# Router choices of three pairs placed into the last chain's waits, four links of that chain made otherwise, residual sums on GpSimd, and all orders laid anew

**Profiler page.** How to read it: one execution, slowest core, us unless ns; L and a number is a source line. 1 busy time by engine, 2 the same in 40 slices (tenths; PEclk the granted TensorE clock), 3 DMA queues, 4 the chain that set the end, 5 groups by cost and what they waited for, 6 DMA issues and landing times.

```text
span 685.4 us, 14720 instructions; the slowest of 8 cores (678.1 to 685.4 us)
## 1 busy us (share of the span) xinstructions
PE 468.7 (68%) x3717; PEld 275.1 (40%) x3717; DVE 517.8 (76%) x2505; ACT 432.7 (63%) x1194; POOL 162.3 (24%) x194
## 2 busy tenths in 40 slices
...
## 3 DMA queue, kind: packets, MB, share of 16 engines
...
...
## 4 chain that ended last, share of the span: by engine, by line
PE 31%; ACT 25%; issue 20%; DVE 19%; POOL 2%; DMA 1%; ACTq 1%; DVEq 0%; POOLq 0%; SPq 0%
DVE w_s L2003 7%; DVE m L1998 5%; PE ps_s L756 3%; ACT e_s L1410 3%; ACT squared L1485 3%; PE ps_s L873 3%; ACT w_s L1400 2%; PE ps_s L765 2%; PE ps_y L784 2%; PE ps_y L890 2%; ACT w_s L1397 2%; PE ps_vx L1067 1%; ACT w_s L1417 1%; POOL hp L1585 1%; ACT e L1294 1%
## 5 line engine op out<-in xcount | busy, mean ns | idle before, releaser
L2003 DVE MATCH_REPLACE8 w_s<-m,w_s 128x188 f32<-128x188 f32 x672 | 220.4, 336 | 0.0
L1998 DVE MAX8 m<-w_s 128x8 f32<-128x188 f32 x576 | 169.4, 340 | 0.0
L1590 POOL TENSOR_TENSOR e_s<-e_s,w_s 128x564 f32<-128x564 f32 x32 | 44.2, 1380 | 211.9 <-ACT w_s L1417 211.8
L1585 POOL TENSOR_TENSOR hp<-hrg 128x376 f32<-128x376 f32 (+1 forms) x80 | 65.1, 829 | 75.6 <-ACT hrg L1332 65.9
L873 PE MATMUL ps_s<-hn1T,pack_up 128*128 128x376 f32 (+1 forms) x160 | 62.0, 477 | 5.7 <-ACT hrg L1332 4.1
L1053 PE MATMUL ps_u<-pack_tok,e_s 128*128 128x128 f32 x64 | 24.1, 377 | 60.7 <-POOL e_s L1590 49.4
L1294 ACT ACTIVATE e<-ps_s 128x752 f32<-128x752 f32 x64 | 51.1, 798 | 18.6 <-PE ps_y L788 14.7
L1417 ACT ACTIVATE w_s<-w_s,nmax 128x188 f32<-128x188 f32 x96 | 36.6, 447 | 38.6 <-DVE w_s L2003 38.6
L1425 ACT COPY pt<-ps_u 128x380 f32<-128x380 f32 x64 | 30.1, 471 | 42.3 <-PE ps_u L1055 42.0
L1067 PE MATMUL ps_vx<-pt,vp 128*32 128x188 f32 (+2 forms) x384 | 38.6, 355 | 20.9 <-ACT pt L1425 20.7
L1330 ACT ACTIVATE hrg<-ps_s,pack_down 128x376 f32<-128x376 f32 (+1 forms) x80 | 41.6, 520 | 17.1 <-PE ps_s L874 15.6
...
## 6 DMA issues: line engine op xcount, KB each, us to landing
...
hsum<-in_rows SPq DMA_DIRECT2D x1, 2.5 KB
```

What stands on the lines that cost most here:

```text
L1585: pool.tensor_tensor(hp[:, e % RING, c], hr[:, e % RING, c], hg[:, e % RING, c], ALU.mult).then_inc(*pool_f.step(f"hp{e}"))
L1590: pool.tensor_tensor(e_s[:, k], e_s[:, k], w_s[:, k], ALU.subtract).then_inc(*pool_t.step(f"kept{k}"))
L1998: dve.max(m8[:, k, t, :], w_s[:, k, t, :]).then_inc(*dve_t.step(f"k{k}r{r}m{t}"))
L2003: dve.match_replace(w_s[:, k, t, :], m8[:, k, t, :], w_s[:, k, t, :], NEG)\
```

**Timings so far.**

| | before |
| --- | --- |
| time, median of 3 runs (lowest to highest) | 686.12 us (685.75 to 686.65) |
| profiled execution | 686.91 us, span of its slowest core 685.4 us |
| busy VectorE / TensorE / ScalarE / GpSimd | 517.8 / 468.7 / 432.7 / 162.3 us |
| VectorE busy, 565.0 to 649.3 us | 83.61 of 84.30 us |
| end of the last top-k step | 649.3 us |
| one matmul of the projection's bias (two in the chain), as placed on the chain of waits | 0.66 and 0.68 us |
| first to last step of the choice of pair 3 | 676.96 to 681.40 us |

**Reference program.**

```python
h = L0_tok(x)                                  # dense layers, then a strided convolution: 375 tokens to 188
h = h + L0_attn(layernorm(h))                  # 32 heads of width 2
h = h + L0_ffn(layernorm(h))                   # 16 experts, 2 per token
h = h + L1_attn(layernorm(h))                  # 8 heads of width 8
h = h + L1_ffn(layernorm(h))

def L1_attn(x):                                # top 19 of the scores (int(64 * 0.3)) of each query are kept
    attn = einsum('bhnd,bhmd->bhnm', q, k) * scale
    _, top_idx = top_k(attn, k_val)
    attn = softmax(attn + mask)                # mask: 0 at top_idx, -inf elsewhere
    return einsum('bhnm,bhmd->bhnd', attn, v) @ proj_w.T + proj_b

def L1_ffn(x):                                 # a router takes the best half of the tokens
    weights = x @ wr + br
    sel = the CAP tokens of the largest weights
    y = (gelu(sel @ w1 + b1) @ w2 + b2) * weights of sel
    return x + y put back at the places of sel
```

**Patch.** The choices of pairs 0 and 1 now follow the last top-k step and a new step `lk`, ahead of the quotient `ba` of pair 3, and the choice of pair 2 stands between `ba` and `bn` of pair 3. In the last chunk of pair 3 the exponentials are released tile by tile, and VectorE (`lk`) subtracts where GpSimd did. The projection's bias is one matmul issued ahead of the projection, into another PSUM tile. ScalarE computes one Gelu of a spare element right after the root of the last norm. The last product of pair 3 reads PSUM. The residual sums of pairs 0 to 2 are GpSimd's. The orders and `FILLS` are written anew throughout; of these only the ends are shown.

```diff
-DVE_BACK = ["rec1", "yn1", "h3"] + ln_steps("r") + ["hn3", "hsum"]
+DVE_BACK = ["rec1", "yn1", "h3"] + ln_steps("r") + ["hn3"]
...
@@ DVE_ORDER, its end
-mx:4 nh:4 max:3.0 max:3.1 max:3.2 max:3.3 max:3.4 max:3.5 max:3.6 max:3.7 ch:0.0 ch:0.1 ch:0.2 ch:0.3 ch:0.4 ch:0.5
-ch:0.6 ch:0.7 ch:0.8 ch:0.9 ch:0.10 ch:0.11 ch:1.0 ch:1.1 ch:1.2 ch:1.3 ch:1.4 ch:1.5 ch:1.6 ba:2 ch:1.7 ch:1.8
-ch:1.9 ch:1.10 ch:1.11 bn:2 ch:2.0 ch:2.1 ch:2.2 ch:2.3 ch:2.4 ch:2.5 ch:2.6 ch:2.7 ch:2.8 ch:2.9 ch:2.10 ch:2.11
-ba:3 bn:3 ch:3.0 ch:3.1 ch:3.2 ch:3.3 ch:3.4 ch:3.5 ch:3.6 ch:3.7 ch:3.8 ch:3.9 ch:3.10 ch:3.11 rest:0
+mx:4 nh:4 max:3.0 max:3.1 max:3.2 max:3.3 max:3.4 max:3.5 max:3.6 max:3.7 ba:2 bn:2 lk:0 ch:0.0 ch:0.1 ch:0.2 ch:0.3
+ch:0.4 ch:0.5 ch:0.6 ch:0.7 ch:0.8 ch:0.9 ch:0.10 ch:0.11 ch:1.0 ch:1.1 ch:1.2 ch:1.3 ch:1.4 ch:1.5 ch:1.6 ch:1.7
+ch:1.8 ch:1.9 ch:1.10 ch:1.11 ba:3 ch:2.0 ch:2.1 ch:2.2 ch:2.3 ch:2.4 ch:2.5 ch:2.6 ch:2.7 ch:2.8 ch:2.9 ch:2.10
+ch:2.11 bn:3 ch:3.0 ch:3.1 ch:3.2 ch:3.3 ch:3.4 ch:3.5 ch:3.6 ch:3.7 ch:3.8 ch:3.9 ch:3.10 ch:3.11 rest:0
...
@@ FILLS, its end (top-k steps issued ahead of each entry of DVE_ORDER)
-    0, 4, 30, 39, 4, 0, 0, 0, 0, 0, 0, 0, 1, 1, 1, 1, 0, 0, 0, 0, 0, 0, 0, 1, 1, 0, 1, 1, 1, 1, 6, 1, 6, 1, 1, 18, 0,
-    0, 0, 0, 0, 0, 0, 1, 1, 11, 1, 237
+    1, 1, 1, 1, 1, 1, 0, 1, 14, 40, 1, 19, 1, 9, 1, 1, 47, 1, 1, 1, 10, 1, 1, 1, 1, 1, 8, 1, 1, 27, 5, 1, 1, 60, 2,
+    10, 1, 1, 17, 1, 25, 25, 1, 9, 1, 8, 1, 1, 246
...
@@ POOL_ORDER, its end
+x:4.0 x:4.1 x:4.2 x:4.3 x:4.4 x:4.5 x:4.6 x:4.7 kept:2.1 x:4.8 x:4.9 residual:1 keep:2 x:4.10 x:4.11 x:4.12 x:4.13 x:4.14
+x:4.15 kept:2.2 kept:2.3 kept:2.4 gains:3 rests:3.0 rests:3.1 kept:2.5 kept:2.6 kept:2.7 residual:2 keep:3 kept:3.0 kept:3.1
+kept:3.2 kept:3.3 kept:3.4 kept:3.5 kept:3.6
...
                 if m == 0 and k < CHUNKS:
-                    pe.wait_ge(*pool_t.of(f"kept{k}", i))
+                    if (i, k) == (PAIRS - 1, CHUNKS - 1):
+                        pe.wait_ge(*dve_last.of("t2", 0))
+                    else:
+                        pe.wait_ge(*pool_t.of(f"kept{k}", i))
                     if k:
...
                 to_tokens(y1, ps_u).then_inc(*pe_b.step("y1T"))
+                pe.matmul(ps_v[0:TP, 0:2 * P].rearrange("p (t c) -> p t c", t=2), ones[BIAS_ROW:BIAS_ROW + 1, 0:TP],
+                          projb1.unsqueeze(1).broadcast_to([1, 2, P]), start=True, stop=False, skip_group_check=True)
...
                 for t in range(2):
-                    o = ps_u[0:TP, P * t:P * t + P]
-                    pe.matmul(o, yn1T[:, TP * t:TP * t + TP], w_proj[:, 1], start=True, stop=False)
-                    last = pe.matmul(o, ones[BIAS_ROW:BIAS_ROW + 1, 0:TP], projb1, start=False, stop=True)
+                    last = pe.matmul(ps_v[0:TP, P * t:P * t + P], yn1T[:, TP * t:TP * t + TP], w_proj[:, 1], start=False,
+                                     stop=t == 1, skip_group_check=True)
                 last.then_inc(*pe_b.step("proj1"))
...
+                if (i, k) == (PAIRS - 1, CHUNKS - 1):
+                    for t in range(3):
+                        act.wait_ge(*dve_t.of(f"k{k}r{ROUNDS - 1}r{t}", i))
+                        act.activation(w_s[:, k, t, :], w_s[:, k, t, :], ACT.Exp, bias=nmax[:, k, t:t + 1]).then_inc(*act_last.step(f"t{t}"))
+                    return
                 act.wait_ge(*dve_t.of(f"k{k}r{ROUNDS - 1}r2", i))
...
                 root(lnt[:, 1, rows], lnt[:, 2, rows], lnt[:, 3, rows], tag, n)
+                if (tag, n) == ("r", PAIRS - 1):
+                    act.activation(spark[:, 1:2], spark[:, 0:1], ACT.Gelu_apprx_tanh)
...
+            def residual(i):
+
+                pool.wait_ge(*dve_b.of("hn3", i))
+                pool.tensor_tensor(hsum[:, i], h3[:], hn3[:], ALU.add).then_inc(*pool_h.step("hsum"))
+
             def order_tokens(_):
...
+            def kept_last(_):
+
+                k = CHUNKS - 1
+                for t in range(3):
+                    dve.wait_ge(*act_last.of(f"t{t}", 0))
+                    dve.tensor_tensor(e_s[:, k, t], e_s[:, k, t], w_s[:, k, t], ALU.subtract).then_inc(*dve_last.step(f"t{t}"))
+
             def back_attended(i):
...
                 dve.wait_ge(*pool_k.of("h2k", i))
+                before(dve, pool_h, "hsum", i)
                 kept_rows = h2k[:].rearrange("p (u t) c -> p t u c" if i == 0 else "p (t u) c -> p t u c", t=2)
                 dve.tensor_tensor(h3[:].rearrange("p (t u) c -> p t u c", t=2),
-                                  ps_u[0:TP, 0:256].rearrange("p (t u c) -> p t u c", t=2, u=2), kept_rows, ALU.add)\
+                                  ps_v[0:TP, 0:256].rearrange("p (t u c) -> p t u c", t=2, u=2), kept_rows, ALU.add)\
                    .then_inc(*dve_b.step("h3"))
                 dve.wait_ge(*dve_b.of("hn3", i))
-                dve.tensor_tensor(hsum[:, i], h3[:], hn3[:], ALU.add).then_inc(*dve_b.step("hsum"))
+                if i == PAIRS - 1:
+                    dve.tensor_tensor(hsum[:, i], h3[:], hn3[:], ALU.add).then_inc(*dve_h.step("hsum"))
...
                 dve.wait_ge(*dve_c.of("ch9", i))
-                dve.wait_ge(*act_b.of("ffTc", i))
-                dve.tensor_tensor(ffy[:, i], ffy[:, i], over(taken[:, i]), ALU.mult).then_inc(*dve_c.step("ch10"))
+                if i == PAIRS - 1:
+                    dve.wait_ge(*pe_b.of("ffT", i))
+                else:
+                    dve.wait_ge(*act_b.of("ffTc", i))
+                fed = ps_u[0:TP, 0:256].rearrange("p (n c) -> p n c", n=4) if i == PAIRS - 1 else ffy[:, i]
+                dve.tensor_tensor(ffy[:, i], fed, over(taken[:, i]), ALU.mult).then_inc(*dve_c.step("ch10"))
                 yield True
                 dve.wait_ge(*dve_c.of("ch10", i))
+                dve.wait_ge(*(dve_h.of("hsum", 0) if i == PAIRS - 1 else pool_h.of("hsum", i)))
                 dve.tensor_tensor(ffy[:, i], ffy[:, i], hsum[:, i], ALU.add).then_inc(*dve_c.step("ch11"))
```

More of the change, by code:

```diff
@@ L213 @@
 PE_ORDER = """
[L214 to L238, removed]
@@ L239 @@
-val:2.13 val:2.14 spread:0 val:2.15 spread:1 val:2.16 y1T:2 yn1T:2 proj1:2 h3T:2 route:2 ffz0:2 spread:2 ffz1:2
+x:1.16 x:0.16 x:4.16 x:3.16 x:2.16 tok:0.0 tok:0.1 tok:0.2 wc:0.0 tok:0.3 wc:0.1 tok:0.4 tok:0.5 tok:0.12 v0:0
+tok:0.13 tok:1.0 tok:1.1 tok:1.2 tok:1.3 rows:0.0 rows:0.1 rows:0.2 rows:0.3 tok:1.4 rows:0.4 rows:0.5 a:0.0 a:0.1
+rows:0.6 rows:0.7 a:0.2 tok:1.5 a:0.3 a:0.4 a:0.5 a:0.6 tok:1.12 a:0.7 a:0.8 tok:1.13 a:0.9 a:0.10 y0T:0 tok:2.0
+a:0.11 tok:2.1 yn0T:0 a:0.12 a:0.13 tok:2.2 proj0:0 a:0.14 tok:2.3 hn1T:0 tok:2.4 gate:0 a:0.15 a:0.16 tok:2.5
@@ new lines @@
+a:0.17 gT:0 x:0.0 x:0.1 y0T:1 x:0.2 x:0.3 yn0T:1 x:0.4 x:0.5 proj0:1 x:0.6 x:0.7 rows:1.0 x:0.8 x:0.9 hn1T:1 x:0.10
+rows:1.1 x:0.11 gate:1 x:0.12 tok:2.12 x:0.13 rows:1.2 x:0.14 x:0.15 rows:1.3 x:0.17 gT:1 rows:1.4 moeT:0 x:1.0
+x:1.1 rows:1.5 x:1.2 x:1.3 rows:1.6 x:1.4 x:1.5 rows:1.7 x:1.6 x:1.7 v0:1 hn2T:0 x:1.8 x:1.9 qk1:0 x:1.10 x:1.11
+tok:2.13 x:1.12 x:1.13 x:1.14 x:1.15 a:1.0 a:1.1 x:1.17 a:1.2 moeT:1 fheads:0 a:1.3 a:1.4 score:0.0 a:1.5 a:1.6
+score:0.1 a:1.7 hn2T:1 a:1.8 a:1.9 a:1.10 a:1.11 qk1:1 score:0.2 a:1.12 a:1.13 score:0.3 a:1.14 a:1.15 fheads:1
@@ new lines @@
+a:1.16 a:1.17 score:0.4 score:0.5 score:0.6 rows:2.0 rows:2.1 score:0.7 y0T:2 rows:2.2 yn0T:2 rows:2.3 rows:2.4
+proj0:2 rows:2.5 rows:2.6 rows:2.7 val:0.0 val:0.1 v0:2 hn1T:2 gate:2 gT:2 x:2.0 x:2.1 tok:3.0 x:2.2 x:2.3 tok:3.1
+x:2.4 x:2.5 tok:3.2 x:2.6 x:2.7 tok:3.3 x:2.8 x:2.9 tok:3.4 x:2.10 x:2.11 tok:3.5 x:2.12 x:2.13 x:2.14 x:2.15
+tok:3.12 a:2.0 tok:3.13 a:2.1 x:2.17 v1:0 a:2.2 a:2.3 val:0.2 moeT:2 a:2.4 val:0.3 a:2.5 a:2.6 val:0.4 a:2.7 val:0.5
+a:2.8 val:0.6 hn2T:2 a:2.9 qk1:2 val:0.7 a:2.10 a:2.11 val:0.8 a:2.12 val:0.9 a:2.13 val:0.10 a:2.14 a:2.15 val:0.11
@@ new lines @@
+a:2.16 val:0.12 a:2.17 heads:1 y0T:3 val:0.13 yn0T:3 score:1.0 val:0.14 score:1.1 proj0:3 score:1.2 score:1.3
+val:0.15 score:1.4 hn1T:3 rows:3.0 score:1.5 score:1.6 score:1.7 val:0.16 rows:3.1 y1T:0 rows:3.2 gate:3 yn1T:0
+rows:3.3 proj1:0 rows:3.4 rows:3.5 gT:3 rows:3.6 v1:1 x:3.0 x:3.1 rows:3.7 x:3.2 h3T:0 v0:3 route:0 ffz0:0 x:3.3
+x:3.4 x:3.5 ffz1:0 x:3.6 x:3.7 x:3.8 x:3.9 ffo:0 x:3.10 ffT:0 x:3.11 x:3.12 x:3.13 val:1.0 x:3.14 x:3.15 val:1.1
+a:3.0 x:3.17 val:1.2 moeT:3 a:3.1 a:3.2 a:3.3 val:1.3 a:3.4 a:3.5 val:1.4 a:3.6 a:3.7 val:1.5 a:3.8 a:3.9 a:3.10
@@ new lines @@
+hn2T:3 a:3.11 qk1:3 a:3.12 a:3.13 a:3.14 val:1.6 a:3.15 a:3.16 val:1.7 a:3.17 y0T:4 val:1.8 yn0T:4 val:1.9 proj0:4
+heads:2 val:1.10 score:2.0 score:2.1 val:1.11 score:2.2 val:1.12 score:2.3 hn1T:4 score:2.4 score:2.5 gate:4
+score:2.6 val:1.13 score:2.7 gT:4 v1:2 val:1.14 x:4.0 x:4.1 val:1.15 x:4.2 x:4.3 val:1.16 x:4.4 x:4.5 y1T:1 x:4.6
+x:4.7 yn1T:1 x:4.8 x:4.9 proj1:1 x:4.10 x:4.11 x:4.12 x:4.13 x:4.14 x:4.15 h3T:1 x:4.17 route:1 ffz0:1 moeT:4 ffz1:1
+ffo:1 ffT:1 val:2.0 val:2.1 val:2.2 hn2T:4 val:2.3 qk1:4 val:2.4 val:2.5 val:2.6 val:2.7 val:2.8 val:2.9 heads:3
@@ L240 @@
```

(57 more changed lines are left out.)

12 lines of the change are left out of this document (7 added, 5 removed), and 9 rows, old and new, of the table FILLS.

**Predicted.** The prediction took VectorE, feeding the top-k rounds, to bound the kernel from about 325 to 649.3 us, with a chain of small links behind. 14 us off that stretch less 1 us of chain gave 13 us, so 673 us, range 666 to 680.

**After the run.** Run time went down by 2.8%.

The kernel after takes 667.54 us (median of 4 runs, 666.54 to 669.19) where the kernel before takes 686.38 us in the same comparison: ratio 0.9722, 95% interval 0.9689 to 0.9754, so 2.8% or 18.8 us faster. The forecast was 673 us in a range of 666 to 680.

The account below looks back on a forecast made before the run.

Parts of the forecast that it names:

- the full stretch: From about 325 to 649.3 us, where VectorE feeds the top-k rounds through one queue and was said to bound the kernel.
- 13 us of choices: Full stretch: comparisons, waiting, products, last sums and ranks of three router choices leave it, about 13 us with some overlap.
- 1.5 us residual sum: Full stretch: a residual sum cost VectorE 1.5 us there; three of four go to GpSimd.
- grow by about 1 us: Last chain: with the choices in its idle time and quicker links, about 1 us longer as a whole.
- waits of 6.5 and 2.8 us: Last chain: about 6.5 us remains of a 9.4 us wait; a 4.1 us wait loses about 1.3 us.
- Two choices stuck out: Last chain: two choices, 8.7 us, in about 6.5 us of remaining wait, so about 2.3 us sticks out.
- the third: Last chain: a 4.3 us choice meets the shortened 4.1 us wait and sticks out by about 1.5 us.
- 14 us that the forecast took out of the full stretch: Full stretch: with choices and residual sum gone, the top-k rounds should end about 14 us earlier.
- 14 less 1: Whole kernel: 14 us off the full stretch less 1 us of longer chain, so 13 us gained.
- a danger: Re-laid orders bring scores later to a starving VectorE; if its 17.8 idle us doubled, 691 us; slower overall 0.06.
- used up by the choices: Last chain: subtraction saves an estimated 1.8 us, bias matmuls about 1.3 us; the choices outlast the shortened waits.
- The Gelu table load: Last chain: moved earlier, it acts beside the spread and comparisons, which end last; counted as nothing.

**Why the direction and the range were right and the size was short.**

**The main cause.** The kernel is faster by 18.8 us (686.4 to 667.5 us), and two parts of the change make nearly all of it, each shown alone. Moving the router choices of pairs 0 to 2 out of the full VectorE stretch into the last chain, with nothing else, gave a ratio of 0.9826, 11.9 us; the new orders with nothing else gave 0.9906, 6.5 us. Multiplied they are 0.9734; the whole change is 0.9722, so the times show nothing left for the quicker links of the chain and the moved residual sums. Of the 6.5 us some 3.8 us are found in the middle of the kernel, in VectorE's waits; how the part ahead of it came to be shorter stays open (below).

**Right: the full stretch is VectorE's, and what leaves it comes off the end.** The forecast took 13 us of choices and a 1.5 us residual sum out of it. With the choices alone moved, VectorE's stretch from the last pair's first replacement to its 42nd went from 40.3 to 28.9 us, 11.4 us, of which 10.9 us is busy time (38.15 to 27.21 us). The term of 13 us for the choices was somewhat too large: their steps overlap, and where they had stood a wait of 1.5 us for the projection of pair 2 came to light.

**Right: the chain pays little.** It was said to grow by about 1 us, as choices of 4.3 us each meet waits of 6.5 and 2.8 us that the quicker links leave. It grew by 0.7 us (36.1 to 36.8). Two choices stuck out by 2.2 us (forecast 2.3) and the third by 2.0 us (forecast 1.5), handovers included. With the choices put back among the top-k steps and the quicker links kept, the chain took 33.0 us: the choices cost it 3.8 us and the links save it 3.1 us, both as the forecast's terms add up.

**The residual sum of 1.5 us: its size has a cause, its gain was hardly seen.** One of VectorE's four residual sums in the kernel before took 1.47 us, on every core the one of pair 2; the others took 0.42 us. Timeline of core 0 before (start us, us, engine, line):

```profile
563.26 1.37 POOL L1590 TENSOR_TENSOR e_s<-e_s,w_s 128x564 f32<-128x564 f32 x1 [3.83 <-ACT w_s L1417]
563.44 1.47 DVE L2025 TENSOR_TENSOR hsum<-h,hn 94x256 f32<-94x256 f32 x1
```

GpSimd's subtraction had begun 0.18 us earlier, and the sum ended 0.28 us after it. The Trainium skill, page "SBUF — State Buffer", section "SBUF: two separate sides", says that a VectorE operation with two SBUF inputs and a GpSimd operation that reads SBUF share a port pair that the first holds for its whole instruction while the other waits. The trace agrees: the sum took 1.47 us against 0.42 us alone, and ended only after the subtraction. As a GpSimd step the sum takes 0.72 us, and no wait of VectorE's is for it. No run moved the sums alone. Of the 14 us that the forecast took out of the full stretch, choices, sums and links together took 12.7 us off middle and last top-k (344.4 to 331.7 us) while the orders stayed old; the choices alone took 11.4, so 1.3 us is left for sums and links, where 1.5 us had been said for one sum.

**The step that failed: the re-laid orders were counted as nothing, save as a danger.** The forecast's sum was 14 less 1 for choices, sums and links, and for the orders it held only that scores might come later to a starving VectorE (17.8 us idle from 270 to 325 us). That stretch stayed as it was, 36.7 us busy against 37.2. The gain that the traces show came behind it, where VectorE looked full: with the new orders alone the middle, from the second pair's first replacement to the last pair's first, went from 235.8 to 232.0 us (and the part ahead from 303.0 to 299.0 us, of which below). In the middle the waits for score copies fell from 5.6 to 2.2 us and the 2.9 us of waits for roots went. The whole change without the new orders measured 0.9810, 13.0 us (interval 10.5 to 15.6), the forecast's sum; the new orders are what it lacked. No term of the sum brings the time below 673 us: that 667.5 us still lies in the range of 666 to 680 us is owed to the range's width.

**The links: used up by the choices, as forecast, and a gain elsewhere that wasn't.** The links are the last subtraction on VectorE, the bias matmul ahead of the projection, the early Gelu and the last product from PSUM. Without choices in it the chain is 33.0 us, so subtraction and bias together shorten it by 3.1 us from 36.1. With the choices in it, it is 36.8 us with the new links and 36.4 us with the old: with the new ones VectorE is the longer side there, and with the old ones it waits 0.4 us. The forecast didn't see that the bias matmul ahead of the projection would spare VectorE a wait of 1.6 us for pair 2 inside the full stretch. The links together are worth about 1 us by the traces, and the times can't tell it (0.9722 against 0.9732). The Gelu table load of 1.28 us did leave the place between router and hidden layer, and the spread and the comparisons still end last there, with the same wait of 8.1 us for the spread before and after.

**What stays open.** The part ahead of the middle is 297.7 to 299.0 us in four kernels with the new orders and 300.0 to 303.1 us in three with the old (medians of eight cores), but single cores overlap, 294.4 to 302.4 and 295.4 to 307.1 us. On the cores before, the granted clock from 0 to 160 us was mostly 0.93 of full speed, after mostly 0.94 to 0.96 (means over its two levels, 1.2 and 2.4 GHz). Two cores with the old orders, in the kernel with all but the orders changed, were granted 0.88 over the whole part and took 295.4 and 296.1 us, where a core of the kernel after took 297.6 us at 0.89 and one of the kernel before 303.1 us at 0.85. So at a clock as high the old orders were no slower there on these two cores. But the clock alone doesn't order the cores either: before, the quickest, 296.6 us, had only 0.86 up to 160 us. How much of the 2 to 5 us there is order and how much clock, and whether the orders bring the clock about, isn't separated. Nor is it known which engine's order does it: the orders wait on one another, and taking the old order of one engine alone wasn't tried.
